# A four-layer graph network on 8 cores: five weight transfers issued from ScalarE's queue instead of SyncE's

**Profile.** The page is one execution under the profiler, slowest core; times in us unless marked ns, Lnnn a source line. Parts: engine busy times, 40 slices in busy tenths (PEclk is TensorE's granted clock), DMA queues, the critical chain, the costliest instruction groups (busy, mean ns, idle before and its releaser), DMA issues.

```text
span 247.4 us, 6594 instructions; the slowest of 8 cores (241.1 to 247.4 us)
## 1 busy us (share of the span) xinstructions
PE 218.8 (88%) x2354; PEld 189.0 (76%) x2354; DVE 197.5 (80%) x510; ACT 201.8 (82%) x743; POOL 149.9 (61%) x159
## 2 busy tenths in 40 slices
PE   5895799999999999999999999999999999894730
PEld 2784488898887989898988899889988889773510
DVE  1661169998966797879899989988999969899985
ACT  3468379999899989998999899998999999762420
POOL 1007107474757375757487648764895396978673
PEclk9799599999999999999999999999999999997555
DMA  5896000110010001000100100010001000010022
GB/s 126 187 94 219 4 3 1 45 42 4 0 45 3 0 5 44 3 3 0 45 0 4 44 3 3 0 45 1 4 3 42 3 1 3 1 45 0 10 74 87
DMA packets 7726, 7.70 MB, mean 31 GB/s; under 512 B 519, under 2 KB 7694, under 8 KB 7694
## 3 DMA queue, kind: packets, MB, share of 16 engines
q1 hardware_dynamic: 7694, 7.28, 11.9%
HBM read 5.18 MB, written 2.10 MB: 29 GB/s over the span
## 4 chain that ended last, share of the span: by engine, by line
PE 27%; DVE 20%; ACT 19%; POOL 14%; issue 11%; DMA 6%; SPq 2%; POOLq 0%; DVEq 0%
ACT probs L711 11%; PE ring L355 6%; POOL probs L1326 5%; PE ring L405 5%; PE ring L430 5%; DMA b_last<-in_L_gnn_ln_beta 4%; PE scores L395 3%; ACT pT L725 3%; POOL rstd_I L1346 2%; PE ring L468 2%; PE ring L418 2%; DMA x_in_A<-in_x 2%; DVE stats_I L1020 2%; DVE pre_sum L1061 2%; DVE neg_max L988 1%
## 5 line engine op out<-in xcount | busy, mean ns | idle before, releaser
L1326 POOL TENSOR_TENSOR probs<-probs,inv_denom 128x512 f32<-128x512 f32 x64 | 65.7, 1049 | 58.5 <-DVE inv_denom L994 58.5
L711 ACT ACTIVATE probs<-scores,neg_max 128x128 f32<-128x128 f32 x256 | 93.4, 425 | 0.5 <-DVE neg_max L988 0.5
L711 ACT ACTIVATION_READ_ACCUMULATOR probs<-scores,neg_max 128x1 f32 x256 | 67.4, 263 | 0.0
L988 DVE TENSOR_REDUCE neg_max<-scores 128x4 f32<-128x512 f32 x64 | 40.9, 681 | 7.8 <-PE scores L395 7.8
L725 ACT COPY pT<-ring 128x512 f32<-128x512 f32 x64 | 37.3, 628 | 10.6 <-PE ring L405 10.3
L405 PE MATMUL ring<-ident,probs 128*128 128x128 f32 x256 | 36.5, 279 | 4.8 <-POOL probs L1326 4.4
L405 PEld LDWEIGHTS ring<-ident,probs 128*128 128x128 f32 x256 | 28.6, 142 | 10.6 <-issue 6.5
L395 PEld LDWEIGHTS scores<-kT,qT 32*128 32x128 f32 x512 | 17.6, 191 | 5.4 <-issue 5.2
L395 PE MATMUL scores<-kT,qT 32*128 32x128 f32 x512 | 21.3, 293 | 0.5 <-ACT kT L696 0.4
L418 PE MATMUL ring<-pT,v 128*32 128x128 f32 x512 | 18.7, 277 | 0.6 <-ACT pT L725 0.6
L981 DVE TENSOR_TENSOR xT_lo<-ring,xT_hi 128x512 fp32r<-128x512 f32 x16 | 10.9, 680 | 10.2 <-ACT xT_hi L677 10.2
(11 more groups left out here) (139 smaller groups left out, 622.6 us busy)
## 6 DMA issues: line engine op xcount, KB each, us to landing
x_in_A<-in_x SPq DMA_DIRECT2D x8, 256.0 KB, 2.7
out<-result SPq DMA_DIRECT2D x7, 256.0 KB, 2.1
stage_A<-in_L_gnn_w_qkv SPq DMA_DIRECT2D x3, 256.0 KB, 4.9
stage_A<-in_L_gnn_w_proj SPq DMA_DIRECT2D x1, 256.0 KB, 7.0
stage_B<-in_L_gnn_Wq SPq DMA_DIRECT2D x1, 256.0 KB, 10.8
stage_B<-in_L_gnn_Wk SPq DMA_DIRECT2D x1, 256.0 KB, 12.3
stage_B<-in_L_gnn_Wv SPq DMA_DIRECT2D x1, 256.0 KB, 13.0
stage_B<-in_L_gnn_Wo SPq DMA_DIRECT2D x1, 256.0 KB, 12.0
```

Of the source, the lines that this page charges most:

```text
L711: last = nc.scalar.activation(probs[s][:, b, h, :], scores[g][:, slot * P:(slot + 1) * P], ACT.Exp, bias=neg_max[s][:, g, slot:slot + 1], ...
L988: nc.vector.tensor_reduce(neg_max[u % 2][:, g, :], scores[g][:].rearrange("p (n k) -> p n k", k=P), AX_X, ALU.max, negate=True).then_inc(m ...
L1326: tt(probs_, probs_, by, ALU.mult).then_inc(probs_ready[b * FC + c], 1)
```

**Timings so far.**

| what | before |
|---|---|
| median of 3 runs | 247.44 us (247.03 to 249.12) |
| profiled execution: its own time / span of its slowest core | 249.17 us / 247.4 us |
| spans of the 8 cores | 241.1 to 247.4 us |
| busy: PE, ACT, DVE, POOL | 218.8, 201.8, 197.5, 149.9 us |
| `xT_hi`, ScalarE's first work on data, starts | 4.85 us |
| `kT` of unit 0 on ScalarE (`save_k(0)`) starts | 11.81 us |
| issue of gamma on SyncE | 6.42 us |
| issues of Wq, Wk, Wv, Wo, conv weight on SyncE start | 6.89, 7.37, 7.88, 12.16, 15.71 us |
| ScalarE waits for a block of `stage_B` | 1.0 us |

**Computes.**

```python
x = ln(x + L0(x))   # masked attention, 8 heads; o = heads @ w_proj + b_proj; L0 = o + ln(o) * gamma + beta
x = ln(x + L1(x))   # masked attention with Wq, Wk, Wv, Wo and their biases
x = ln(x + norm_adj @ (x @ weight) + bias)             # graph convolution
A = adj @ x ; C = A + b                                # the last layer's two weights are both adj
x = ln(x + max_over_nodes(relu(A + (C - A))))          # x: (128 graphs, 128 nodes, 256 features)
```

**Change tried.** The loop that issues the five blocks moves from SyncE's list to the head of ScalarE's. Sources, targets and semaphores stay the same.

```diff
@@ block.sync
             for dst, name, of in row_loads[:3]:
                 sp.dma_start(dst[:], row(name)).then_inc(rows_loaded[of], 16)
-            for src, dst, _, _, name, _ in weight_blocks[BLOCKS_A:]:
-                sp.dma_start(dst, src).then_inc(weights_loaded[name], 16)
             for dst, name, of in row_loads[3:]:
                 sp.dma_start(dst[:], row(name)).then_inc(rows_loaded[of], 16)
@@ block.scalar
         def _(act):
+            for src, dst, _, _, name, _ in weight_blocks[BLOCKS_A:]:
+                act.dma_start(dst, src).then_inc(weights_loaded[name], 16)
+
             def split_weights(first, end):
```

**Forecast.** The prediction took transfers to bound the start and TensorE the steady state. With save_k +3.6 us mostly absorbed, gamma +1.1 and TensorE's resumption +1.3, it took +1.8 us in all: 249.2 us, range 246.4 to 251.8.

**Effect.** Change in run time: +0.94%.

| | before | changed |
|---|---|---|
| median of 20 runs | 247.32 us | 249.33 us |
| ratio to before (95% interval) | 1 | 1.0094 (1.0072 to 1.0117) |
| profiled execution: its own time / longest span | 249.17 / 247.4 us | 248.62 / 246.8 us |
| spans of the 8 cores, mean | 241.1 to 247.4, 243.2 us | 244.2 to 246.8, 245.4 us |

The changed kernel is slower by 0.9%. Five of the 20 runs before and two of the 20 changed ran in a slower state or over 1.5% above the fastest of their kernel; the ratio leaves them out, and without them the medians are 247.03 and 249.32 us, 2.3 apart. The slowest core of its profile is a little quicker than that of before (246.8 against 247.4): one execution's slowest core is a poor witness here.

What follows compares the result with a forecast made beforehand.

Steps and rivals of the forecast that it cites:

- TensorE is busy 88% of the span, so a microsecond lost at the start is mostly still missing at the end: Whole kernel: the start is bound by transfers, the steady state by TensorE, so start losses mostly remain at the end.
- Sharing makes the block w_proj up to 4.6 us later: Start: at half rate w_proj lands about 14.8 instead of 10.2; save_k moves +3.6 us, mostly taken up by ScalarE's idle time.
- ScalarE's issues and table load cost it little: Head of ScalarE's list: five issues of some 0.46 us and the table load fit its wait for x until 4.85.
- The chain runs through gamma: Layer A's start: gamma lands about 21 (+1.1 us), third x load starts at 23.1, TensorE resumes near 27.5 (+1.3 us).
- Gamma had Wq and Wk ahead of it: Transfers before gamma: two late blocks preceded it before, all five in the changed kernel, hence about 21 instead of 19.9.
- What of the first delay isn't absorbed, +1.8 us: Whole span: the total loss taken for the change, +1.8 us, giving 249.2 us.
- The other side: Rows run faster without weights in their way: gamma lands at 17, third x at 21, 2.5 us less, 245.0 us.

**Why the prediction came out right, and where its path was wrong.**

The forecast was 249.2 us, and 249.33 was measured (ratio 1.0094, 1.0072 to 1.0117).

**The main cause** is that the five later weight blocks share the 16 DMA engines with layer A's blocks, which all work waits for: on core 4 the first three of these took 8.8 us from issue to landing in the median, in place of 4.7. The block of k, needed first after q's, is split at 11.9 us instead of 7.4 (means of the 8 cores), the second x is transposed at 18.0 instead of 14.2, and behind the third group of transposes of probabilities, near 30 us, every core repeats the time of before almost to the tenth: 215.6 to 216.3 us to the end. Against these +3.9 us stand 1.7 us that the mean core no longer spends on late rows and a late third x: +2.2 us in the profiled executions. Over the other executions on record the mean core lost 3.3 us and the slowest, which sets the time, 2.3. Three runs separate the bytes from the queue and from ScalarE. With the same blocks interleaved into SyncE's own list, and ScalarE issuing nothing, k's block came at 10.0 us (1.0 of the 2.6 us is its later issue) and the kernel took 248.21 us, 0.5% over before. With five issues added at the head of ScalarE's list that move a sixteenth of the bytes in as many packets, the second x was transposed at 14.5, 0.3 us later than before. With ScalarE kept busy until 4.73 us and no transfer moved it took 246.79 us, no slower than before (0.9912 to 1.0003). The run with the small issues took 249.19 us all the same (1.0046 to 1.0204 of before): TensorE waited up to 3.6 us for the third x there, and why is open.

**Point by point.**

- *TensorE is busy 88% of the span, so a microsecond lost at the start is mostly still missing at the end.* Right, and more than mostly from that point on: the rest is the same on all cores.
- *Sharing makes the block w_proj up to 4.6 us later, and with it ScalarE's copy of k, save_k(0), 3.6 us later.* The size was right in the mean of the cores, 12.4 to 15.9, +3.5 us; on core 6, from which it was worked out, it was +4.6 (11.81 to 16.45). The first block to bite was k's, though, with ScalarE idle for 4.4 us ahead of it on the slowest core; w_proj's wait behind it was 0.8 us.
- *ScalarE's issues and table load cost it little.* Right, by the run with ScalarE kept busy.
- *The chain runs through gamma: gamma 1.1 us later, then the third x, and TensorE resumes 1.3 us later for it, at 27.5.* **This step failed.** No core of the changed kernel waits for the third x. In the mean of the cores b_last, the sum that waits for gamma, started at 19.9 instead of 16.0 and the third x landed at 24.7 instead of 23.8, but TensorE's own work brought it there only at 26.3. On core 6 both were earlier than before, and not later: b_last at 18.96 (19.87 before), the third x at 23.7 (26.2). That TensorE came to it at 27.6 there, as forecast, is luck: its own earlier work was late. With a third buffer, so that the third x waited for neither gamma nor a residual, the changed kernel took 249.74 us, no gain. The forecast had taken core 6, the slowest of the profile, for the typical one. There TensorE lost 6.5 us: it waited 2.0 for GpSimd, which gamma had held up, then 2.5 for the third x, and then ran at a granted clock of 0.50; the other seven lost 0 to 3.1. The wait for the third x was not gamma's alone either: with the same third buffer in the kernel before, TensorE still waited 3.6 us on its slowest core, as the transfer stood behind the five later blocks (247.89 us, no gain).
- *Gamma had Wq and Wk ahead of it.* This was misread: gamma was issued at 6.42, ahead of Wq at 6.89. The sum behind it doesn't come out either: from 23.1 a load of 4.13 us or less ends by 27.2, not near 27.5.
- *What of the first delay isn't absorbed, +1.8 us.* The total was nearly right (+2.0 in the medians), by luck in part, from a wrong split: the delay at the front (+3.9) is the loss, and what absorbs 1.7 of it is that TensorE no longer waits for the third x, which the forecast had made the end of the chain, 1.3 us later.
- *The other side: the rows run faster, the third x lands at 21, 2.5 us less.* The wait for the third x went, but not by this road: gamma took 11.0 us instead of 9.4 in the mean of the cores (less only on core 0, 9.9 instead of 10.4, and on core 6, 10.2 instead of 13.4), and the second x's transposes were 3.9 us later.

What stays open: how the wait for the third x could be removed without the delay at the front. Issuing the late blocks from ScalarE only after save_k(0) brought k's block back to 7.6 us and three cores to spans of 241.2 and 241.3, but held ScalarE in these issues for 3.4 to 8.1 us on three cores, and took 249.47 us. What such an issue waits for is not shown.

**What to carry to other kernels.**

Moving a transfer to another engine's queue saves the issuing engine's time, not the DMA engines' (1.42 and 1.47 MB in the same 6 us here): if it lets later bytes start beside those that the first work waits for, every block of the first work lands later. Where the work behind the start repeats unchanged, find a fixed point and compare it on all cores; the slowest core of one profile may be bound by something the others never meet. An issue that may take microseconds should not stand in the list of an engine with work to do. And a late small transfer can cost through another engine's list: here a row held GpSimd, and GpSimd TensorE.

**What the runs showed of the hardware.**

- Two queues moved 1.47 MB from 2 to 8 us on core 4, one queue 1.42 MB. The Trainium skill, page "DMA: Bandwidth & Descriptors", section "Queues, rings and completion order", says that each DMA engine takes turns between the queues it has work for, packet by packet. The landings agree with the taking of turns: Wq, Wk and Wv of ScalarE's queue landed 3.8 to 8.1 us after their issues while layer A's blocks took 8.8 in place of 4.7. That the turns are packets no run here shows.
- An issue of one block can take microseconds on either engine: 4.24 and 3.50 us on SyncE in the kernel before, 2.25 and 4.01 on ScalarE with the issues behind save_k(0), where only two and three blocks stood ahead in its queue and the DMA engines moved 34 to 43 GB/s (14 to 20 us of core 1). Issued at 0.74, ahead of nearly all others, the same five took 0.49 to 0.92 us on core 6 of the changed kernel.
- 1,360 small packets (0.08 MB) took 0.4% of 16 engines' span, 1,360 packets of 1.31 MB took 1.8%: a sixteenth of the bytes cost about a fifth of the time.
- After TensorE had stood for 2.0 us and, with 0.6 us of work between, for 2.5 us more, its granted clock was 0.50 from 26 to 30 us, and the work up to the fixed point took 5.35 us instead of 3.41: 1.9 us lost on top of the waits.
